# A vision tower's embedding stage: three patch tiles are issued ahead of the tables and the identity, the tables are awaited a tile later, and the next stage's loads go out two tiles sooner

## The chip, the cores and the metric

The kernel runs on one core of a Trainium2 chip. The metric is the device time of one execution in microseconds; lower is better. TensorE multiplies matrices, VectorE, ScalarE and GpSimd work on elements, and SyncE issues DMA transfers. Each engine has a queue of its own that it works off in order, and they wait for each other on semaphores.

## The reference

The reference is a tower of four transformer layers over a patch embedding, for 32 images of 3 x 96 x 96. The change touches the embedding alone, which computes this (the rest takes its output):

```python
patches = x cut into 36 patches of 3*16*16 = 768 values         # [32, 36, 768]
tokens = patches @ W_lin.T + b_lin                              # [32, 36, 256]
X = concatenate([class_token, tokens], axis=1) + position_embeddings   # [32, 37, 256]
```

This is the reference in short. Behind it come, four times, an attention and a feed-forward part with layer norms: attention with 16 heads, an int8 feed-forward, a decay attention, a fixed-point feed-forward, another attention, a mixture of experts, a latent attention and a quantised gated unit.

## The kernel before

The host program runs nine stages one behind the other (`tower`); `embed` is the first. Each stage is a block with one program for each engine, and a barrier of all engines stands between two stages (`Stage.clear`). The weights and small vectors of stages lie in two areas each that alternate, so the loads of stage 2 (`next_loads`, with the semaphore `next_sem`) can run while stage 1 works; they go to the odd areas, stage 1's own tables to the even ones.

**Tiles.** Three images make a tile of R = 111 rows (37 tokens each), so there are NT = 11 tiles, numbered 0 to 10. Patches of a tile lie as 768 values over 128 partitions and nf = 6 chunks, [128, 6, 111], 333 KB. The whole input has room on the core (`all_patches`), so loads of patches wait for nothing.

**Split matmul.** Patches and weights are split in a high part (rounded on ScalarE, `xp[0]`, `wp[0]`) and a low part (the rest, on VectorE, `xp[1]`, `wp[1]`); high x high, low x high and high x low are summed. With 6 chunks that is 18 matmuls a tile (`split_matmul`, line 155). The parts of a tile have three buffers (SPLITS), so ScalarE's high part of tile t waits for TensorE's tile t - 3; the sums have four banks (BANKS), so TensorE's tile t waits for the write of X of tile t - 4.

**Order on the queues.** It is written out by hand. SyncE issues the weights and tile 0 in thirds, the patches of tile 1 (line 192), the five tables (line 193, `load_next`: rowmask, tok_add, tok_pos, clips, identity) and tiles 2 to 10 (line 195). ScalarE: weights and tile 0 by thirds (208, 210), then the high parts (214), at the end a sigmoid of clips. VectorE: the low parts of the thirds (222, 224), then for each tile its low part (234) and from tile 2 on the write of X of tile t - 2 (`add_tables`, line 228: sums x rowmask + tok_add). Ahead of the first X, behind low part 2, it waits for all tables, adds tok_pos to tok_add (237) and casts the identity to bf16 (238). GpSimd fills two small constants, waits on the semaphore `low` and issues the seven loads of the next stage (line 202): L_wqkv of 768 KB, L_wo of 256 KB and five small ones, 1.23 MB. `low` counts 3 with tile 0 and one more with each tile, so 8 is the low part of tile 5.

Of the kernel before, what the change touches and what calls it, by code (L numbers as in the profile page):

```python
# [24 lines left out]
NT = -(-B // PER)  # L25
# [18 lines left out]
def after(eng, sem, n):  # L44

    if not isinstance(n, int) or n > 0:
        eng.wait_ge(sem, n)
# [83 lines left out]
def load_next(sp, loads, sem):  # L131
    for dst, src in loads:
        sp.dma_start(dst, src).then_inc(sem, 16)
# [11 lines left out]
def cols(ap, n, w):  # L145
    return ap.rearrange("p (n w) -> p n w", n=n, w=w)


def split_matmul(core, out, left, right, first, last):

    passes = [(a, b) for a in range(len(left)) for b in range(len(right)) if a + b < 2]
    for n, (a, b) in enumerate(passes):
        mm = core.nc.tensor.matmul(out, left[a], right[b], start=first and n == 0, stop=last and n == len(passes) - 1)  # L155
    return mm
# [3 lines left out]
def embed(core, weights, tables, mine, next_loads, next_sem):  # L160

    nc, X = core.nc, core.X  # L170
    nf = 6
    SPLITS = 3
    BANKS = 4
    with ExitStack() as stack:
        st = Stage(core, stack, "embed")
        sb = lambda n, s, d=F32: stack.enter_context(nc.sbuf_tensor(n, s, d))
        patches = sb("all_patches", [128, NT, nf, R])
        xp = [sb("patches_high", [128, SPLITS, nf, R], F32R), sb("patches_low", [128, SPLITS, nf, R], F32R)]
        wp = [sb("projection_high", [128, nf, D], F32R), sb("projection_low", [128, nf, D], F32R)]
        THIRDS = [slice(0, 2), slice(2, 4), slice(4, 6)]  # L180
        w_in = [st.sem(f"w_in{n}") for n in range(len(THIRDS))]
        first_in = [st.sem(f"first_in{n}") for n in range(len(THIRDS))]
        patches_in = [st.sem(f"patches_in{t}") for t in range(1, NT)]
        high, low, w_high, w_low, y_ps, y_done, added = st.sems("high low w_high w_low y_ps y_done added")
        wl, wl_dram = cols(weights["tok_w"], nf, D), cols(core.dram["tok_w"], nf, D)
        with nc.Block() as block:
            @block.sync
            def _(sp):
                for n, c in enumerate(THIRDS):
                    sp.dma_start(wl[:, c], wl_dram[:, c]).then_inc(w_in[n], 16)  # L190
                    sp.dma_start(patches[:, 0, c], core.dram["patches"][0][:, c]).then_inc(first_in[n], 16)
                sp.dma_start(patches[:, 1], core.dram["patches"][1]).then_inc(patches_in[0], 16)
                load_next(sp, tables, mine[0])
                for t in range(2, NT):
                    sp.dma_start(patches[:, t], core.dram["patches"][t]).then_inc(patches_in[t - 1], 16)

            @block.gpsimd
            def _(pool):
                nc.gpsimd.memset(core.nhalf[:, :], -0.5)
                nc.gpsimd.memset(core.eps[:, :], LN_EPS)  # L200
                pool.wait_ge(low, 8)
                load_next(pool, next_loads, next_sem)

            @block.scalar
            def _(act):
                for n, c in enumerate(THIRDS):
                    act.wait_ge(w_in[n], 16)
                    nc.scalar.activation(wp[0][:, c], wl[:, c], ACT.Copy).then_inc(w_high, 1)
                    act.wait_ge(first_in[n], 16)
                    nc.scalar.activation(xp[0][:, 0, c], patches[:, 0, c], ACT.Copy).then_inc(high, 1)  # L210
                for t in range(1, NT):
                    act.wait_ge(patches_in[t - 1], 16)
                    after(act, y_ps, t - SPLITS + 1)
                    nc.scalar.activation(xp[0][:, t % SPLITS], patches[:, t], ACT.Copy).then_inc(high, 1)
                act.wait_ge(mine[0], mine[1])
                nc.scalar.activation(core.sig[:], weights["clips"], ACT.Sigmoid)

            @block.vector
            def _(dve):
                for n, c in enumerate(THIRDS):  # L220
                    dve.wait_ge(w_high, n + 1)
                    nc.vector.tensor_tensor(wp[1][:, c], wl[:, c], wp[0][:, c], ALU.subtract).then_inc(w_low, 1)
                    dve.wait_ge(high, n + 1)
                    nc.vector.tensor_tensor(xp[1][:, 0, c], patches[:, 0, c], xp[0][:, 0, c], ALU.subtract).then_inc(low, 1)

                def add_tables(t):
                    dve.wait_ge(y_ps, t + 1)
                    nc.vector.scalar_tensor_tensor(
                        X[:R, t, :], core.bank(t % BANKS)[:R, 0:D], weights["rowmask"], weights["tok_add"],
                        ALU.mult, ALU.add).then_inc(y_done, 1)  # L230

                for t in range(1, NT):
                    dve.wait_ge(high, t + 3)
                    nc.vector.tensor_tensor(xp[1][:, t % SPLITS], patches[:, t], xp[0][:, t % SPLITS], ALU.subtract).then_inc(low, 1)
                    if t == 2:
                        dve.wait_ge(mine[0], mine[1])
                        nc.vector.tensor_tensor(weights["tok_add"], weights["tok_add"], weights["tok_pos"], ALU.add).then_inc(added, 1)
                        nc.vector.tensor_copy(core.identb[:, :], core.ident[:, :])
                        dve.wait_ge(added, 1)
                    if t >= 2:  # L240
                        add_tables(t - 2)
                add_tables(NT - 2)
                add_tables(NT - 1)

            @block.tensor
            def _(pe):
                for t in range(NT):
                    if t:
                        pe.wait_ge(low, t + 3)
                    after(pe, y_done, t - BANKS + 1)  # L250
                    for c in range(nf):
                        if t == 0 and c % 2 == 0:
                            pe.wait_ge(w_low, c // 2 + 1)
                            pe.wait_ge(low, c // 2 + 1)
                        mm = split_matmul(core, core.bank(t % BANKS)[:R, 0:D], [x[:, t % SPLITS, c, :] for x in xp],
                                          [x[:, c, :] for x in wp], c == 0, c == nf - 1)
                    mm.then_inc(y_ps, 1)
        st.clear()
# [3075 lines left out]
```

## Time and profile before

| | us |
|---|---|
| median of three runs | 1080.83 (1077.96 to 1081.02) |
| the profiled execution | 1086.38 |
| its span, first to last instruction | 1084.6 |
| the embedding stage in it: first matmul, last X | 5.36, 37.16 |
| first matmul of the next stage | 38.41 |

TensorE is busy 84% of the span, VectorE 56%, ScalarE 49%, GpSimd 31%; the mean granted clock of TensorE is 0.893. Times in a timeline are from the span's start. "PEclk" is the share of full clock that TensorE was granted. Matmuls are pipelined, so their durations overlap.

### The profile page before, as it was taken

To read this page: it belongs to the slowest core of one execution; us is meant where nothing else is said; L and a number is where in the kernel's file an instruction comes from. 1 tells how busy PE (TensorE), PEld (TensorE's weight loads), DVE (VectorE), ACT (ScalarE), POOL (GpSimd) and SP (SyncE) were. 2 spreads that over 40 slices of the span, in tenths; PEclk is the share of its full clock that TensorE was granted. 3 is DMA by queue.
4 is the path that set the end of the run, shared out by engine and by line. 5 is a ranking of instruction groups with operands and counts; after the bars stand their busy time and mean duration, and the time that the engine had idled before them with its cause. 6 is when DMAs were issued, how large, how long until landed. Compare 5 with 4: busy or idle time off the path is not lost. (4 is left out here: it accounts for less than half of the span.)

```text
span 1084.6 us, 26194 instructions
## 1 busy us (share of the span) xinstructions
PE 912.9 (84%) x10336; PEld 676.5 (62%) x10336; DVE 603.9 (56%) x1295; ACT 530.5 (49%) x948; POOL 336.7 (31%) x433
## 2 busy tenths in 40 slices
PE   6889958499999799878996399999688999998566
PEld 6778725377777557657885144444467777777424
DVE  4565656666666379765663624232564464433476
ACT  3345538566656289744452165554223333442346
POOL 1211320545543100021322325442364453432102
PEclk9999968799999889888997599999799998998885
DMA  6200030200000100001103952323210000000001
GB/s 220 87 2 2 4 112 10 83 1 3 0 0 1 42 6 1 1 4 46 35 23 102 404 159 48 49 41 57 66 77 3 2 2 3 3 2 2 1 1 45
DMA packets 24595, 47.40 MB, mean 44 GB/s; under 512 B 4752, under 2 KB 16390, under 8 KB 23843
## 3 DMA queue, kind: packets, MB, share of 16 engines
q1 hardware_dynamic: 20147, 39.09, 10.5%
q0 software_dynamic: 4336, 6.74, 3.3%
q8 instruction: 80, 1.31, 0.5%
q14 instruction: 32, 0.26, 0.1%
HBM read 38.35 MB, written 7.47 MB: 42 GB/s over the span
## 5 line engine op out<-in xcount | busy, mean ns | idle before, releaser
L2883 PE MATMUL psum<-L2f_EW,weights_even 128*64 x176 | 82.3, 611 | 0.5 <-ACT weights_even L2571 0.3
L2884 PE MATMUL psum<-L2f_W,weights_even 128*64 128x512 f32 x176 | 82.3, 611 | 0.0
L2525 POOL DMA_INDIRECT expert_sums<-weights_even,L2f_target x20 | 36.7, 1833 | 75.0 <-DVE weights_even L2767 65.8
L1096 PE MATMUL psum<-L_cT,weights_odd 128*128 128x222 f32 (+1 forms) x192 | 48.3, 385 | 13.3 <-DVE L_by_sin L983 11.3
L2780 DVE TENSOR_TENSOR weights_even<-psum,weights_even 128x512 f32<-128x512 f32 x22 | 15.2, 691 | 72.9 <-PE psum L2884 70.9
L2352 PE MATMUL psum<-weights_even,L1f_H 128*111 128x256 f32 x176 | 47.2, 426 | 7.8 <-DVE L1f_H L2279 7.8
L915 ACT ACTIVATE L_U<-psum 128x592 f32<-128x592 f32 x32 | 21.2, 664 | 62.5 <-PE psum L1147 62.5
L443 ACT ACTIVATE L_PT<-psum 101x296 f32<-101x296 f32 x64 | 27.0, 421 | 49.0 <-PE psum L650 49.0
L2883 PEld LDWEIGHTS psum<-L2f_EW,weights_even 128*64 128x64 f32 x176 | 22.8, 139 | 43.7 <-issue 43.7
L2579 ACT ACTIVATE L2f_W<-L2f_EW 128x1024 f32 x44 | 46.3, 1052 | 6.5 <-PE psum L2884 5.9
L1096 PEld LDWEIGHTS psum<-L_cT,weights_odd 128*128 128x128 f32 x192 | 36.0, 212 | 18.7 <-issue 14.9
L2352 PEld LDWEIGHTS psum<-weights_even,L1f_H 128*111 128x111 f32 x176 | 34.9, 201 | 19.3 <-DVE L1f_H L2279 9.7
L384 POOL TENSOR_TENSOR L_rs<-L_mv,ln_eps 111x2 f32<-111x2 f32 (+1 forms) x12 | 3.0, 253 | 138.9 <-DVE L_mv L543 132.1
L983 DVE TENSOR_TENSOR L_by_cos<-psum,vectors_odd 128x444 f32<-128x444 f32 (+1 forms) x48 | 27.0, 563 | 33.9 <-PE psum L1096 31.9
L1170 PE MATMUL psum<-weights_odd,L_OT 128*111 128x256 f32 x176 | 41.8, 392 | 0.7 <-ACT L_OT L931 0.5
L2932 PE MATMUL psum<-L2f_EW,weights_even 128*64 x176 | 41.6, 379 | 0.0
L2933 PE MATMUL psum<-L2f_W,weights_even 128*64 128x256 f32 x176 | 41.6, 379 | 0.0
L155 PE MATMUL psum<-L1a_W_high,L1a_xT_high 128*111 128x512 f32 x88 | 39.1, 444 | 1.7 <-DVE L1a_xT_low L1420 1.7
L650 PE MATMUL psum<-ident,L_P 101*101 101x101 f32 x256 | 37.0, 268 | 1.9 <-ACT L_PT L443 1.2
L2334 PE MATMUL psum<-L1f_XT,weights_even 128*128 128x333 f32 (+1 forms) x128 | 37.1, 436 | 1.3 <-ACT L1f_XT L2148 0.7
L2932 PEld LDWEIGHTS psum<-L2f_EW,weights_even 128*64 128x64 f32 x176 | 24.0, 137 | 21.9 <-issue 12.3
L1170 PEld LDWEIGHTS psum<-weights_odd,L_OT 128*111 128x111 f32 x176 | 31.0, 181 | 8.6 <-issue 1.4
(506 smaller groups left out, 2655.8 us busy)
## 6 DMA issues: line engine op xcount, KB each, us to landing
L2f_EW<-experts SPq DMA_DIRECT2D x24, 512.0 KB, 13.6
weights_even<-L_w SPq DMA_DIRECT2D x4, 1024.0 KB
all_patches<-patches SPq DMA_DIRECT2D x10, 333.0 KB, 7.9
expert_sums<-L_blank SPq DMA_DIRECT2D x1, 1184.0 KB
weights_odd<-L_wo SPq DMA_DIRECT2D x1, 1024.0 KB
expert_rows<-X SPq DMA_DIRECT2D x5, 192.0 KB
expert_sums<-X SPq DMA_DIRECT2D x5, 192.0 KB
weights_even<-tok_w SPq DMA_DIRECT2D x3, 256.0 KB, 3.9
```

The costliest lines, as they stand in the source:

```text
L155: mm = core.nc.tensor.matmul(out, left[a], right[b], start=first and n == 0, stop=last and n == len(passes) - 1)
L650: mm = nc.tensor.transpose(core.bank(PTB)[:PR, 128 * i:128 * i + PR], P[:PR, s % 2, 2 * cq:2 * cq + 2].rearrange("p e k -> p (e k)")[:, 0: ...
L1096: mm = nc.tensor.matmul(bank[:, h * NC2:h * NC2 + width(u)], wu[:, (2 * g + h) * 128:(2 * g + h + 1) * 128], cT[:, u % 2, n // 4, 0:width( ...
L1170: mm = nc.tensor.matmul(core.bank(M2)[:R, 0:D], OT[:, c, first:first + R], wo[:, c, :], start=c == 0, stop=c == 7)
L2334: mm = nc.tensor.matmul(core.bank(bank)[:, 0:k * R], w1[:, kk, c * 128:(c + 1) * 128], XT[:, kk, group_cols(t0, k)], start=kk == 0, stop=k ...
L2352: mm = nc.tensor.matmul(y_bank(t), H[:, c, t * R:(t + 1) * R], w2[:, c, :], start=False, stop=c == nf - 1 and (t % 2 == 1 or t == NT - 1))
L2525: nc.gpsimd.indirect_dma_start(sums[:, :], bass.IndirectOffsetOnAxis(ap=target[:, j:j + 1], axis=0), Y[:, j % 2, :], None, compute_op=ALU. ...
L2579: nc.scalar.activation(W1[:, part], EW[:, owns[j], part], ACT.Copy).then_inc(sem, 1)
L2883: nc.tensor.matmul(core.bank(bank)[PAIR[0], :], xsT[:, j % 2, c, PAIR[0]], own, start=c == 0, stop=c == KD - 1)
L2884: mm = nc.tensor.matmul(core.bank(bank)[PAIR[1], :], xsT[:, j % 2, c, PAIR[1]], cols(W1[:, part], KD, NF)[:, c], start=c == 0, stop=c == K ...
L2932: nc.tensor.matmul(core.bank(5)[PAIR[0], 0:D], left[:, PAIR[0]], own, start=c == 0, stop=c == 3)
L2933: mm = nc.tensor.matmul(core.bank(5)[PAIR[1], 0:D], left[:, PAIR[1]], cols(W1[:, DOWN], 4, D)[:, c], start=c == 0, stop=c == 3)
```

## The change

SyncE issues the patches of tiles 1 to 3 ahead of the tables, then tiles 4 to 10. VectorE waits for the tables behind the low part of tile 3 instead of tile 2, and then writes X of tiles 0 and 1 one behind the other. GpSimd waits for `low` at 6 (the low part of tile 3) instead of 8 (tile 5).

```diff
--- before.py
+++ after.py
@@ -189,16 +189,16 @@
                 for n, c in enumerate(THIRDS):
                     sp.dma_start(wl[:, c], wl_dram[:, c]).then_inc(w_in[n], 16)
                     sp.dma_start(patches[:, 0, c], core.dram["patches"][0][:, c]).then_inc(first_in[n], 16)
-                sp.dma_start(patches[:, 1], core.dram["patches"][1]).then_inc(patches_in[0], 16)
-                load_next(sp, tables, mine[0])
-                for t in range(2, NT):
+                for t in range(1, NT):
+                    if t == 4:
+                        load_next(sp, tables, mine[0])
                     sp.dma_start(patches[:, t], core.dram["patches"][t]).then_inc(patches_in[t - 1], 16)
 
             @block.gpsimd
             def _(pool):
                 nc.gpsimd.memset(core.nhalf[:, :], -0.5)
                 nc.gpsimd.memset(core.eps[:, :], LN_EPS)
-                pool.wait_ge(low, 8)
+                pool.wait_ge(low, 6)
                 load_next(pool, next_loads, next_sem)
 
             @block.scalar
@@ -232,12 +232,13 @@
                 for t in range(1, NT):
                     dve.wait_ge(high, t + 3)
                     nc.vector.tensor_tensor(xp[1][:, t % SPLITS], patches[:, t], xp[0][:, t % SPLITS], ALU.subtract).then_inc(low, 1)
-                    if t == 2:
+                    if t == 3:
                         dve.wait_ge(mine[0], mine[1])
                         nc.vector.tensor_tensor(weights["tok_add"], weights["tok_add"], weights["tok_pos"], ALU.add).then_inc(added, 1)
                         nc.vector.tensor_copy(core.identb[:, :], core.ident[:, :])
                         dve.wait_ge(added, 1)
-                    if t >= 2:
+                        add_tables(0)
+                    if t >= 3:
                         add_tables(t - 2)
                 add_tables(NT - 2)
                 add_tables(NT - 1)
```

On SyncE, from the last third of tile 0's patches on (all_patches 128x666 is a whole tile, the five rows of line 133 are the tables). Before:

```order
L191 DMA all_patches<-patches 128x222
L192 DMA all_patches<-patches 128x666
L133 DMA vectors_even<-rowmask 111x1
L133 DMA vectors_even<-tok_add 111x256
L133 DMA vectors_even<-tok_pos 111x256
L133 DMA vectors_even<-clips 128x2
L133 DMA ident<-identity 128x128
L195 DMA all_patches<-patches 128x666 x9
```

and now:

```order
L191 DMA all_patches<-patches 128x222
L195 DMA all_patches<-patches 128x666 x3
L133 DMA vectors_even<-rowmask 111x1
L133 DMA vectors_even<-tok_add 111x256
L133 DMA vectors_even<-tok_pos 111x256
L133 DMA vectors_even<-clips 128x2
L133 DMA ident<-identity 128x128
L195 DMA all_patches<-patches 128x666 x7
```

Two patch tiles moved ahead of the five tables.

On VectorE, from the low part of tile 1 on (patches_low is a low part, line 237 the add of the tables, 238 the cast, 228 an X). Before:

```order
L234 TENSOR_TENSOR patches_low<-all_patches,patches_high 128x666 [waits embed_high] x2
L237 TENSOR_TENSOR vectors_even<-vectors_even 111x256 [waits weights_loaded_0]
L238 CAST identb<-ident 128x128
L228 SCALAR_TENSOR_TENSOR X<-psum,vectors_even 111x256 [waits embed_y_ps,embed_added]
L234 TENSOR_TENSOR patches_low<-all_patches,patches_high 128x666 [waits embed_high]
L228 SCALAR_TENSOR_TENSOR X<-psum,vectors_even 111x256 [waits embed_y_ps]
L234 TENSOR_TENSOR patches_low<-all_patches,patches_high 128x666 [waits embed_high]
L228 SCALAR_TENSOR_TENSOR X<-psum,vectors_even 111x256 [waits embed_y_ps]
```

and now:

```order
L234 TENSOR_TENSOR patches_low<-all_patches,patches_high 128x666 [waits embed_high] x3
L237 TENSOR_TENSOR vectors_even<-vectors_even 111x256 [waits weights_loaded_0]
L238 CAST identb<-ident 128x128
L228 SCALAR_TENSOR_TENSOR X<-psum,vectors_even 111x256 [waits embed_y_ps,embed_added]
L228 SCALAR_TENSOR_TENSOR X<-psum,vectors_even 111x256 [waits embed_y_ps]
L234 TENSOR_TENSOR patches_low<-all_patches,patches_high 128x666 [waits embed_high]
L228 SCALAR_TENSOR_TENSOR X<-psum,vectors_even 111x256 [waits embed_y_ps]
```

The low part of tile 3 moved ahead of the wait for the tables and of X of tile 0, and two X's stand together ahead of the low part of tile 4. On GpSimd the rows are the same, with another value in the wait ahead of line 133.

## Rows read from the trace of the kernel before

**Rows 1.** The page, its first line.

```profile
span 1084.6 us, 26194 instructions
```

**Rows 2.** Timeline of TensorE: start, duration, line, operation, [idle before <-releaser].

```profile
11.45 0.37 PE L155 MATMUL psum<-projection_high,patches_high 128*111 128x256 f32 x1 [1.41 <-DVE patches_low L234]
...
13.55 0.28 PE L155 MATMUL psum<-projection_high,patches_low 128*111 128x256 f32 x1
16.17 0.37 PE L155 MATMUL psum<-projection_high,patches_high 128*111 128x256 f32 x1 [2.34 <-DVE patches_low L234]
...
36.84 0.28 PE L155 MATMUL psum<-projection_high,patches_low 128*111 128x256 f32 x1
38.41 0.57 PE L592 MATMUL psum<-ident,X 111*128 111x111 f32 x4 [1.28 <-PEq L128]
```

**Rows 3.** Timeline of VectorE in the embedding stage.

```profile
16.03 0.42 DVE L237 TENSOR_TENSOR vectors_even<-vectors_even 111x256 f32<-111x256 f32 x1
16.36 0.22 DVE L238 CAST identb<-ident 128x128 bf16<-128x128 f32 x1
16.50 0.48 DVE L228 SCALAR_TENSOR_TENSOR X<-psum,vectors_even 111x256 f32<-111x256 f32 x1
16.90 0.84 DVE L234 TENSOR_TENSOR patches_low<-all_patches,patches_high 128x666 fp32r<-128x666 f32 x1
...
20.96 0.85 DVE L234 TENSOR_TENSOR patches_low<-all_patches,patches_high 128x666 fp32r<-128x666 f32 x1 [0.37 <-ACT patches_high L214]
22.26 0.49 DVE L228 SCALAR_TENSOR_TENSOR X<-psum,vectors_even 111x256 f32<-111x256 f32 x1 [0.44 <-PE psum L155]
...
37.16 0.48 DVE L228 SCALAR_TENSOR_TENSOR X<-psum,vectors_even 111x256 f32<-111x256 f32 x1 [1.63 <-PE psum L155]
```

**Rows 4.** Timeline of ScalarE: the high parts of tiles 2 to 4.

```profile
14.47 2.49 ACT L214 ACTIVATE patches_high<-all_patches 128x666 fp32r<-128x666 f32 x3 [3.96 <-DMA all_patches<-patches]
```

**Rows 5.** Timeline of the DMA issues of SyncE.

```profile
3.54 0.43 SPq L192 DMA_DIRECT2D all_patches<-patches  x1
...
5.20 1.83 SPq L133 DMA_DIRECT2D vectors_even<-clips  x1
...
7.55 4.90 SPq L195 DMA_DIRECT2D all_patches<-patches  x9
```

**Rows 6.** Windows: busy time of each engine, granted clock (PEclk), DMA share.

```profile
9.60:13.00 3.40, 1.99 (x17) 1.77 (x16) 0.85 (x1) 0.76 (x1) 0.00 (x0) 1.00 1.04 304
13.00:16.40 3.40, 1.06 (x9) 0.84 (x9) 1.14 (x3) 1.72 (x3) 0.00 (x0) 1.00 1.03 393
16.40:19.84 3.44, 3.44 (x18) 3.44 (x18) 2.49 (x6) 0.56 (x1) 0.00 (x0) 0.50 0.61 232
19.84:23.20 3.36, 3.36 (x30) 3.36 (x29) 1.91 (x4) 1.53 (x2) 1.04 (x2) 1.00 0.07 22
38.40:41.80 3.40, 2.70 (x11) 2.38 (x12) 3.39 (x3) 0.54 (x1) 3.40 (x2) 0.78 0.69 251
```

**Rows 7.** DMA, 18 to 21 us: queue, packets, MB, share of 16 engines.

```profile
q1 hardware_dynamic: 108, 0.23, 19.8%
```

**Rows 8.** DMA, 10 to 12 us: packets by size.

```profile
DMA packets 329, 0.63 MB, mean 315 GB/s; under 512 B 27, under 2 KB 134, under 8 KB 329
```

**Rows 9.** Timeline of GpSimd: first and last of seven load issues.

```profile
22.14 0.82 POOL L133 DMA_DIRECT2D weights_odd<-L_wqkv  x1 [21.27 <-DVE patches_low L234]
...
25.76 0.56 POOL L133 DMA_DIRECT2D vectors_odd<-head_parity  x1
```

**Rows 10.** DMA, 23 to 28.5 us: busy tenths in 40 slices, queue.

```profile
DMA  5000590359938989796997979998977353100000
...
q0 software_dynamic: 400, 1.23, 65.4%
```

**Rows 11.** DMA, 615 to 625 us: both queues.

```profile
q1 hardware_dynamic: 864, 3.15, 80.6%
q0 software_dynamic: 288, 0.79, 21.5%
```

## The prediction

> **What bounds the kernel now.** I read the time of the program first [rows 1], then the embedding stage engine by engine. The change touches nothing else, so its worth is by how many microseconds that stage ends earlier, provided that the next stage moves with it.
>
> The stage's own limit is TensorE. From 16.17 us it runs without a hole to its last matmul at 36.84 us [rows 2]. A tile is 18 matmuls, and the writes of X on VectorE show the pace: X of tile 3 starts at 22.26 us and X of tile 10 at 37.16 us [rows 3], 14.90 us for seven tiles, 2.13 us a tile. Ahead of that there are two holes: 1.41 us ahead of tile 1 (11.45 us) and 2.34 us ahead of tile 2 (16.17 us) [rows 2]. Both end on a low part from VectorE, that on a high part from ScalarE, and ScalarE waited for a DMA: 3.96 us for the patches of tile 2 [rows 4]. So patches are late. The queue says why: patch tile 1 is issued at 3.54 us, then come five small loads (rowmask, tok_add, tok_pos, clips, identity), among which SyncE stands 1.83 us at clips, and patch tile 2 goes out at 7.55 us only [rows 5].
>
> The second hole has a sequel. TensorE's granted clock is 1.00 from 13.00 to 16.40 us and 0.50 (1.2 instead of 2.4 GHz) from 16.40 to 19.84 us; in that stretch are 18 matmuls, against 30 in the next one of nearly that length [rows 6]. Ahead of the fall the engine had stood idle for 2.34 us. The earlier hole of 1.41 us lies in a stretch that stayed at 1.00.
>
> **What late patches mean.** From 18 to 21 us the only traffic is the rest of the patches. It takes 19.8% of 16 engines' time, so about three of them work, and they move 0.23 MB [rows 7]: a fifth or so of each tile is behind on three engines while the others are through. From 10 to 12 us the window holds 107 packets between 512 bytes and 2 KB (134 less 27), among them the table rows of 1 KB [rows 8]; 222 such rows take about 4.1 us at that pace, and this is what puts those three engines behind. An estimate by a rule stands for itself: the Trainium skill, DMA: Bandwidth & Descriptors, section "Why a DMA increments its semaphore by 16 and not by 1", says that a load is spread over the largest number of engines up to 16 that divides both row counts; for the 111 rows of tok_add and tok_pos that is 3. By the rule patch tile 4 waits in the changed kernel on those three; were the tables spread over all 16, it would land earlier than I say and the gain would be the 4.1 us below. The 19.8% speak for the three.
>
> **The change part by part.**
>
> Three patch tiles ahead of the tables. Nothing is added; two issues of some 0.45 us pass five others. Tile 1's own patches are issued as before, so tile 1 starts at 11.45 us again. Tiles 2 and 3 now follow it on the queue. Patch tiles land 0.86 us apart when the queue is full (three high parts of 0.76 us, each started on a landing, take 2.49 us together [rows 4]), so tile 2 is there by about 10.6 and tile 3 by 11.4 us, whatever tile 1 was late by. High parts then follow each other on ScalarE every 0.8 us, low parts every 0.8 us on VectorE, and low part 3 ends at about 13.1 us. TensorE takes tiles 1, 2 and 3 in one piece: tile 1 takes 2.38 us as before (11.45 to 13.83), two more take 2 x 2.13, end 18.1 us. X of tile 3 then starts at about 18.1 instead of 22.26 us: 4.1 us earlier. Of these 2.34 us are the hole and 1.7 us the half clock, which I take to stay at 1.00 since no hole is left ahead of it. Everything behind X of tile 3 goes at TensorE's pace in both kernels, so the gain is 4.1 us less whatever TensorE stands ahead of tile 4.
>
> The tables, now two tiles later. On VectorE low part 4 stands behind the add, the cast and two X's. The steps between their starts are 0.33, 0.14 and 0.40 us, the second X another 0.4 [rows 3]: 1.3 us. Tile 4 needs its low part to start by about 17.0 us, so the tables must be in by 15.7 us. No row shows their landing. They lie ahead of patch tile 2 now, which came at 14.47, and ahead of tile 4 later, so the latest is 14.47 + 2 x 0.86 = 16.2 us, which would cost 0.5 us; the earliest costs nothing. Since patch tile 2 still had its own 0.86 us of rows behind them, I take 15.4 us and nothing. TensorE does not wait for those X's: tile 4 needs X of tile 0 (16.4 us), four banks back.
>
> Patch tile 4. It stands exactly where tile 2 stood, behind all tables, with two more patch tiles ahead: 14.47 + 2 x 0.86 = 16.19 us. From high part 2 to TensorE's start of tile 2 passed 1.70 us (14.47 to 16.17), so tile 4 could start at 17.89 us, and TensorE is free for it at 11.45 + 3 x 2.13 = 17.84 us. Cost 0.05 us, which I leave out, but no margin. SyncE's stand at clips will be longer, as more lies ahead of it, but patch tile 4 would be issued at 8.5 us without more stall, and is wanted on its three engines at about 14.7: 6 us of cover.
>
> The next stage's loads. GpSimd now waits for low part 3 instead of low part 5. It issued 0.33 us after low part 5 (20.96 + 0.85 to 22.14 [rows 3, 9]), so it issues at about 13.4 us, and nothing on its queue behind the seven issues is wanted before the stage's end. Nobody gains: in the trace the loads are issued by 26.32 us and the traffic is over at 28 us, ten before the next stage's first matmul at 38.41 us [rows 2, 9, 10]. But now they meet the patches. They are 1.23 MB and took 65.4% of 5.5 us on 16 engines, 3.6 us each [rows 10]; L_wqkv is 768 KB of it, 2.3 us. Their traffic starts 1.4 us after the issue (the row of forty slices of 0.14 us in [rows 10] fills from the fifth, 23.55 us, to the 36th): at 14.8 us, just when the three engines that are behind come to patch tile 4 (16.19 less 0.86 and a landing). The cost lies between 0 (the patches keep their turn) and 3.6 us (all goes ahead). Where both queues had work, between 615 and 625 us, the hardware queue kept 80.6% and the software queue 21.5% [rows 11]: they share. Tile 4 has eight rows on each such engine, L_wqkv eight of 0.29 us; I take five of these in between, 1.4 us, an estimate nearer to sharing than to either end. Patch tile 5 has, by then, perhaps 2.8 of the 3.6 us in between: 16.19 + 0.86 + 2.8 = 19.85 us, TensorE at 21.55 us, against 17.84 + 1.4 + 2.13 = 21.37: 0.2 us more. Tile 6 comes at 21.5 us at the latest (3.6 us in between), wanted at 22.0, and TensorE takes 2.13 us a tile against 0.86, so none behind it is late.
>
> Sum: 4.1 - 0 - 0 - 1.4 - 0.2 = 2.5 us. The profiled execution took 1086.38 us (span 1084.6), 0.5% over the median of the runs, so its like would be 1083.9 us, and the median 1080.83 goes to 1078.3 us. A hole of 1.4 us is as long as the one that left the clock at 1.00.
>
> The Trainium skill, DMA: Bandwidth & Descriptors, section "Queues, rings and completion order", says that each engine goes round-robin between queues a packet at a time. By it all eight rows of L_wqkv may slip in between the eight of patch tile 4, 2.3 us, and the sum would be 1.8 us.
>
> **Rivals.**
>
> No collision: the early loads arrive a little after the three engines have passed patch tile 4, or wait their turn. For it: 14.8 against 14.7 us is a close race, and the hardware queue kept most at 615 us. Gain 4.1 us, or 3.6 with late tables: 1076.8 us.
>
> Collision and a clock fall: patch tile 4 lands 2.3 us late, TensorE stands about as long as it did ahead of tile 2, and the half clock follows again for 1.7 us. For it: the fall after 2.34 us [rows 6]. Gain 4.1 - 2.3 - 1.7 = 0.1: 1080.7 us.
>
> Slower: the early loads shut the patches out on the three engines until they are through, small loads included; their traffic fills 23.55 to 27.95 us of the trace, 4.4 us. It decides from the point where tile 4's patches land after 16.2 + 4.1 = 20.3 us. Then tile 4 starts 4.4 us late, and with the clock 1.7 more: 6.1 - 4.1 = 2.0 us slower, 1082.8 us. Against it: [rows 11].
>
> The stage ends earlier and the end does not: the next stage's clock falls otherwise. From 38.40 to 41.80 us it is 0.78 of full [rows 6]; one such fall more costs 1.7 us. Nothing waits on an absolute time there, so I give it little. 1080.8 us.
>
> **How the numbers follow.** Partial collision 0.42, none 0.27, collision with clock 0.14, shut out 0.06, gain lost downstream 0.11. A measurement of this kernel can tell 0.3%, 3.2 us, from no change; the forecast is just inside it. Faster by more takes most of the second case, and the light end of the first (collision under 0.9 us), 0.37 in all; slower by more only the worst of the fourth and of the last, 0.04; within, 0.59. The range goes from the 4.1 us, 1076.7, less 1 us for the spread of the runs (1077.96 to 1081.02 in three), 1075.7, to the clock case, 1080.7, and nearly as much, 1081.5. The likeliest case alone has 1077.5 to 1079.6.
>
> **What would show it.** In the changed profile: ScalarE without a DMA wait between tiles 1 and 3, TensorE whole from 11.45 to 18.1 us and the clock at 1.00 there; then one hole ahead of tile 4, ended by a low part that waited for patches (right: 1.0 to 1.8 us, and a few tenths ahead of tile 5); GpSimd's first load at 13.4 us. A hole of under 0.3 us is the first rival; one that ends on the VectorE add, a wait for tables. I am wrong if the distance from TensorE's first matmul to X of tile 10 shrinks by less than 1.2 or more than 3.3 us, or if the span does not follow it.

## The result and the profile after

The changed kernel takes 1076.87 us in the median of 12 runs, against 1081.21 us for the kernel before in 12; the ratio is 0.9953 with a 95% interval of 0.9934 to 0.9972. That is faster by 0.47% (0.28 to 0.66%), 5.1 us by the ratio; the two medians lie 4.34 us apart. The forecast of 1078.3 us was 1.4 us too high, and the range of 1075.7 to 1081.5 holds the median. But the way there was that of the first rival, "no collision" (1076.8 us): no hole stands ahead of tile 4.

| | before | predicted | after |
|---|---|---|---|
| median, us | 1080.83 then, 1081.21 with 12 runs | 1078.3 | 1076.87 |
| TensorE starts tile 1 | 11.45 | 11.45 | 10.26 |
| TensorE at full clock, from | 9.6 (and not from 16.4 to 19.84) | as before, without the fall | 13.2 |
| VectorE's add of the tables | 16.03 | 15.4 | 15.07 |
| high part of tile 4 | 16.2 | 17.6 | 15.64 |
| X of tile 4 starts | 24.38 | | 20.31 |
| X of tile 10 starts | 37.16 | 34.7 | 33.10 |

The span of the changed kernel's profiled execution (first line of the page) is 1075.5 us:

```profile
span 1075.5 us, 26194 instructions
```

Its TensorE timeline answers to [rows 2]:

```profile
7.59 0.52 PE L155 MATMUL psum<-projection_high,patches_high 128*111 128x256 f32 x1 [0.74 <-DVE patches_low L224]
...
13.24 0.28 PE L155 MATMUL psum<-projection_high,patches_low 128*111 128x256 f32 x1
...
34.34 0.57 PE L593 MATMUL psum<-ident,X 111*128 111x111 f32 x4 [1.28 <-PEq L128]
```

From 7.59 us on there is no hole in it; [rows 2] had two. The steps between matmuls are 0.21 us up to 13.24 us and 0.12 from there. The windows (busy time, granted clock in the third column from the end) answer to [rows 6]:

```profile
9.60:13.00 3.40, 3.40 (x18) 3.40 (x17) 1.77 (x3) 0.88 (x2) 0.00 (x0) 1.00 0.66 197
13.00:16.40 3.40, 3.40 (x30) 3.40 (x29) 1.42 (x5) 0.76 (x1) 2.97 (x5) 1.00 0.99 316
16.40:19.80 3.40, 3.40 (x31) 3.40 (x30) 3.18 (x6) 1.53 (x3) 1.20 (x3) 1.00 1.04 407
```

18 matmuls stand in the first, 30 and 31 in the others. The clock column says 1.00 in all three, but the spacing says half clock in the first: ahead of the first rise the column is no evidence, and this text goes by the spacing there. In the trace before, the steps become 0.12 us at 9.6 us. The fall at 16.40 us of [rows 6] is gone.

VectorE, the answer to [rows 3]:

```profile
12.24 0.85 DVE L234 TENSOR_TENSOR patches_low<-all_patches,patches_high 128x666 fp32r<-128x666 f32 x1 [1.63 <-ACT patches_high L214]
15.07 0.43 DVE L237 TENSOR_TENSOR vectors_even<-vectors_even 111x256 f32<-111x256 f32 x1 [1.98 <-DMA ident<-identity]
...
15.55 0.87 DVE L228 SCALAR_TENSOR_TENSOR X<-psum,vectors_even 111x256 f32<-111x256 f32 x2
...
20.31 0.48 DVE L228 SCALAR_TENSOR_TENSOR X<-psum,vectors_even 111x256 f32<-111x256 f32 x1 [0.41 <-PE psum L155]
...
33.10 0.48 DVE L228 SCALAR_TENSOR_TENSOR X<-psum,vectors_even 111x256 f32<-111x256 f32 x1 [1.63 <-PE psum L155]
```

It waited 1.98 us for the tables, ahead of the add, while TensorE worked on. X of tile 10 starts at 33.10 us instead of 37.16, 4.06 us sooner, and the next stage's first matmul at 34.34 instead of 38.41 us. ScalarE, the answer to [rows 4]:

```profile
8.10 1.61 ACT L214 ACTIVATE patches_high<-all_patches 128x666 fp32r<-128x666 f32 x2 [0.23 <-DMA all_patches<-patches]
11.44 0.76 ACT L214 ACTIVATE patches_high<-all_patches 128x666 fp32r<-128x666 f32 x1 [1.73 <-DMA all_patches<-patches]
15.64 1.61 ACT L214 ACTIVATE patches_high<-all_patches 128x666 fp32r<-128x666 f32 x2 [3.44 <-DMA all_patches<-patches]
18.25 0.76 ACT L214 ACTIVATE patches_high<-all_patches 128x666 fp32r<-128x666 f32 x1 [1.00 <-PE psum L155]
```

Patch tile 1 came at 8.1 us, tile 3 at 11.4 (ScalarE waited 1.73 us for it) and tile 4 at 15.6 us; the last row is the first high part that waits for TensorE. SyncE, the answer to [rows 5]:

```profile
3.54 1.38 SPq L195 DMA_DIRECT2D all_patches<-patches  x3
...
6.75 1.92 SPq L133 DMA_DIRECT2D vectors_even<-clips  x1
8.71 1.64 SPq L133 DMA_DIRECT2D ident<-identity  x1
10.39 3.28 SPq L195 DMA_DIRECT2D all_patches<-patches  x7
```

It stands 1.92 us at clips and 1.64 at the identity, and patch tiles 4 to 10 go out at 10.39 us. Last, GpSimd's first load and the DMA queues from its issue to 17.5 us, and from there to 17.8 us:

```profile
13.42 0.82 POOL L133 DMA_DIRECT2D weights_odd<-L_wqkv  x1 [12.55 <-DVE patches_low L234]
```

```profile
q1 hardware_dynamic: 629, 1.36, 99.3%
```

```profile
q1 hardware_dynamic: 39, 0.09, 74.9%
q0 software_dynamic: 6, 0.04, 30.4%
```

The loads were issued at 13.42 us as predicted (13.4). In the 4.1 us behind it the hardware queue alone moved rows (99.3% of 16 engines); the software queue's first rows stand at 17.5 us, when patch tile 4 had long landed.

### The profile page after: what moved, and what is told of

Its sections match the earlier page's. It is cut to its first block and busy times, and to the rows that moved or that the text cites. A ratio compares the mean times of both kernels' runs of the same rounds, so it can differ in the third digit from the quotient of the medians.

```text
span 1075.5 us, 26194 instructions
## 1 busy us (share of the span) xinstructions
PE 904.3 (84%) x10336; PEld 670.3 (62%) x10336; DVE 602.0 (56%) x1295; ACT 530.5 (49%) x948; POOL 336.6 (31%) x433
## 3 DMA queue, kind: packets, MB, share of 16 engines
q1 hardware_dynamic: 20147, 39.09, 10.6%
## 5 line engine op out<-in xcount | busy, mean ns | idle before, releaser
L2781 DVE TENSOR_TENSOR weights_even<-psum,weights_even 128x512 f32<-128x512 f32 x22 | 15.2, 692 | 73.0 <-PE psum L2885 71.0
L916 ACT ACTIVATE L_U<-psum 128x592 f32<-128x592 f32 x32 | 21.2, 664 | 61.9 <-PE psum L1148 61.9
L1097 PEld LDWEIGHTS psum<-L_cT,weights_odd 128*128 128x128 f32 x192 | 36.1, 213 | 19.3 <-issue 15.6
L2933 PEld LDWEIGHTS psum<-L2f_EW,weights_even 128*64 128x64 f32 x176 | 24.0, 137 | 21.9 <-issue 12.3
```

Of the source, the lines that this page charges most:

```text
L1097: mm = nc.tensor.matmul(bank[:, h * NC2:h * NC2 + width(u)], wu[:, (2 * g + h) * 128:(2 * g + h + 1) * 128], cT[:, u % 2, n // 4, 0:width( ...
L2933: nc.tensor.matmul(core.bank(5)[PAIR[0], 0:D], left[:, PAIR[0]], own, start=c == 0, stop=c == 3)
```

## Experiments

The measure is the start of X of tile 10 in one profiled execution ("last X"); the total carries 1 to 10 us from later stages. Where late patches set the end, last X repeats within 0.1 us (37.16, 37.21 and 37.21 us in three traces with the old order). Where they don't, it moves with the time at which TensorE's clock rises, and that differs between traces of one kernel: 9.6 and 12.6 us in the two of the kernel before. Such rise times are the first stretch that a trace records at full clock; the spacing of the matmuls agrees.

### The kernel before, once more

No edit.

> The kernel before, unchanged, once more. Both theories: the embedding stage (start of the last X) ends at 37.2 us again within 0.3 us and ratio 1.00. If the 2.8 us by which the second stage and the 3.4 us by which the eighth stage were shorter in the changed kernel's trace are chance of TensorE's clock, these two stages move by 1 to 4 us here too, between two traces of one kernel; if they come from the change, they stay as in the kernel before within 0.5 us.

Ratio 1.0002 (0.9972 to 1.0032). VectorE's timeline:

```profile
8.90 0.85 DVE L234 TENSOR_TENSOR patches_low<-all_patches,patches_high 128x666 fp32r<-128x666 f32 x1 [0.25 <-ACT patches_high L214]
15.50 0.85 DVE L234 TENSOR_TENSOR patches_low<-all_patches,patches_high 128x666 fp32r<-128x666 f32 x1 [5.75 <-ACT patches_high L214]
...
37.21 0.48 DVE L228 SCALAR_TENSOR_TENSOR X<-psum,vectors_even 111x256 f32<-111x256 f32 x1 [1.63 <-PE psum L155]
```

Last X at 37.21 us, 0.05 us from the 37.16 of [rows 3]. Low part 1 starts at 8.90 us here and at 10.54 us in the first trace of the same kernel: when patch tile 1 lands differs from trace to trace, and TensorE's earlier tile 1 in the changed kernel isn't owed to the change. It doesn't matter to the end, since low part 2 starts at 15.50 us all the same (15.26 in the first trace).

Between the first matmuls of two fixed places in the eighth stage (latent attention), windows of the kernel before, of the changed one and of this run:

```profile
785.01:1021.75 236.74, 206.53 (x3662) 173.13 (x3663) 117.58 (x235) 78.61 (x159) 103.90 (x155) 0.92 0.03 12
```

```profile
778.62:1011.90 233.28, 200.30 (x3662) 168.68 (x3662) 117.86 (x235) 78.65 (x159) 103.78 (x155) 0.95 0.04 12
```

```profile
787.07:1023.85 236.78, 206.22 (x3663) 173.10 (x3663) 117.88 (x235) 78.66 (x159) 103.74 (x155) 0.92 0.03 12
```

236.74, 233.28 and 236.78 us, with a granted clock of 0.92, 0.95 and 0.92 and the same work on the other engines. By the expectation this is the outcome of an effect of the change: the eighth stage stayed within 0.5 us. The other traces speak against it. That stretch, whose code is the same in all, took 239.41 us (clock 0.92) with the new order, early loads and padded tables, and 226.81 us (0.97) with the old order, late loads, padded tables and a warm-up; in the seven traces with early loads it took 231.58 to 239.41 us, in the six with late ones 226.81 to 236.78. It goes with TensorE's clock and shows no relation to the loads.

The second stage is less clear. From its first matmul to the third stage's it took 110.71 us before, 111.61 in this run and 107.95 in the changed kernel. Windows of its first 6 us, before and changed:

```profile
38.41:44.41 6.00, 5.30 (x20) 4.65 (x20) 3.91 (x4) 1.32 (x3) 5.33 (x6) 0.72 0.83 319
```

```profile
34.34:40.34 6.00, 5.28 (x44) 4.54 (x44) 1.15 (x4) 2.74 (x7) 5.34 (x6) 1.00 0.82 324
```

In the kernel before the clock falls there for 3.4 us, which costs some 1.7 us; in the changed kernel it doesn't. Of the traces with late loads five of six have that fall, of those with early loads one of seven, and the whole second stage took 109.40 to 111.61 us with late loads and 106.77 to 110.68 with early ones. So a worth of a microsecond or two of the early loads downstream is possible; no run here separates it from chance.

### The loads alone, back and forth

In all four the edit is the value that GpSimd waits for. First the kernel before with the new value:

```diff
-pool.wait_ge(low, 8)
+pool.wait_ge(low, 6)
```

> The kernel before with the next stage's loads alone going out at the low part of tile 3 (17.7 us) instead of tile 5. Theory that the loads cost nothing to TensorE: last X starts at 37.2 us as before. Rival, that they collide with late patches: a hole in TensorE of 0.5 to 2 us ahead of tile 5 or 6.

Last X at 37.21 us: the earlier loads alone neither bring nor cost the stage anything. The one execution took 1083.44 us, which tells nothing about the total.

The changed kernel with the old value:

```diff
-pool.wait_ge(low, 6)
+pool.wait_ge(low, 8)
```

> The changed kernel with the next stage's loads back at the low part of tile 5. Theory, that these loads neither helped nor hurt at the low part of tile 3: last X at 33.1 us and the same ratio as the changed kernel, 0.995 to 0.997. Rival, that part of the gain downstream comes from loads that are out of the way sooner: ratio 0.998 to 1.000 and a second stage 2 to 4 us longer than in the changed kernel's trace.

Last X at 33.19 us, 0.09 from the changed kernel. TensorE's start of tile 4:

```profile
17.98 0.37 PE L155 MATMUL psum<-projection_high,patches_high 128*111 128x256 f32 x1 [0.48 <-DVE patches_low L234]
```

Here the clock rose at 11.7 us, and TensorE, through with tile 3 sooner than in the changed kernel, stood 0.48 us for patch tile 4, whose high part began at 16.28 us. It starts tile 4 at 17.98 us, against 17.99 in the changed kernel. Ratio 0.9974 (0.9941 to 1.0007). The two expectations for the ratio (0.995 to 0.997, and 0.998 to 1.000) both lie in this interval, so the total leaves open whether the early loads are worth a microsecond or two downstream. In the embedding they are worth nothing.

The changed kernel with the loads as early as they go, behind tile 0:

```diff
-pool.wait_ge(low, 6)
+pool.wait_ge(low, 3)
```

> The changed kernel with the next stage's loads going out behind the low part of tile 0 (at about 9 us instead of 13.42). Theory A, that the software queue's rows start only when most engines have drained the hardware queue: its traffic still starts at 16 to 17.5 us, patch tile 4 lands at 15.6 and the last X stays at 33.1 us. Theory B, that they start about 4 us behind their issue, come what may: traffic from 13 us on, patch tile 4 is 1.5 to 3 us later, a hole of 1 to 2.5 us ahead of tile 4 and the last X at 34 to 36 us.

Neither theory as written: the traffic began 1.5 us behind the issue, not at 16 us and not 4 us later. And here the collision came. GpSimd's issue, then the queues from 10.3 to 12.3 us, then VectorE:

```profile
8.79 0.82 POOL L133 DMA_DIRECT2D weights_odd<-L_wqkv  x1 [7.92 <-DVE patches_low L224]
```

```profile
q0 software_dynamic: 72, 0.44, 81.2%
q1 hardware_dynamic: 204, 0.14, 21.2%
```

```profile
9.80 2.67 DVE L234 TENSOR_TENSOR patches_low<-all_patches,patches_high 128x666 fp32r<-128x666 f32 x3 [1.34 <-ACT patches_high L214]
19.64 0.43 DVE L237 TENSOR_TENSOR vectors_even<-vectors_even 111x256 f32<-111x256 f32 x1 [7.17 <-DMA ident<-identity]
```

The software queue took 81.2% of the engines and the hardware queue was left with 21.2%, with the tables among its rows. VectorE waited 7.17 us for them; the add is at 19.64 instead of 15.07 us, patch tile 4 at 19.82 instead of 15.64. TensorE's start of tile 4:

```profile
21.80 0.56 PE L155 MATMUL psum<-projection_high,patches_high 128*111 128x256 f32 x1 [4.40 <-DVE patches_low L234]
```

Behind this hole of 4.40 us TensorE ran at half clock until 27.9 us. Last X at 39.7 us: 6.6 us later than in the changed kernel. It is the way of the prediction's rival "Slower", the patches shut out and the clock down behind them. (This kernel and the next were executed once, so their totals tell nothing.)

The changed kernel with the loads behind tile 2:

```diff
-pool.wait_ge(low, 6)
+pool.wait_ge(low, 5)
```

> The changed kernel with the loads going out behind the low part of tile 2, at about 11 us: after SyncE's stand of 8.71 to 10.35 us has ended and patch tiles 4 on are being issued. In the changed kernel the loads' rows moved first 4.1 us after the issue (13.42 to 17.5), with the issue at 8.79 us only 1.5 us after it. Theory A, that the loads' rows get in only where an engine has no hardware-queue rows waiting: they start at 16 to 17.5 us here too and the last X stays at 33.1 us. Theory B, that an engine takes turns as soon as both have rows: start at 12.5 us, tables or patch tile 4 late by 1.5 to 4 us, last X at 34.5 to 37 us.

Issued at 12.06 us. The queues from 12 to 16.1 us, and ScalarE:

```profile
q1 hardware_dynamic: 661, 1.34, 101.5%
```

```profile
15.95 1.58 ACT L214 ACTIVATE patches_high<-all_patches 128x666 fp32r<-128x666 f32 x2 [4.26 <-DMA all_patches<-patches]
19.03 0.76 ACT L214 ACTIVATE patches_high<-all_patches 128x666 fp32r<-128x666 f32 x1 [1.50 <-DMA all_patches<-patches]
21.35 0.76 ACT L214 ACTIVATE patches_high<-all_patches 128x666 fp32r<-128x666 f32 x1 [1.56 <-DMA all_patches<-patches]
```

Theory A held as to when: no software row moved for 4.1 us. Then patch tiles 6 and 7 were late (waits of 1.50 and 1.56 us for a DMA), inside the lead that TensorE's queue had. Last X at 33.23 us.

One pattern stands over the kernels whose loads meet hardware-queue traffic, from the issue of L_wqkv to its first rows, with the hardware queue's share of the engines between (the times of its packets over 16 engines' time, which can pass 100%):

| kernel | issue, us | hardware queue's share | lag, us |
|---|---|---|---|
| changed, loads back | 19.41 | 16.9% | 1.5 |
| before, loads alone | 18.13 | 34.7% | 1.5 |
| changed, loads behind tile 0 | 8.79 | 39.2% | 1.5 |
| tables of 112 rows | 12.99 | 104.1% | 3.4 |
| 112 rows and warm-up | 12.04 | 103.5% | 3.9 |
| changed | 13.42 | 99.3% | 4.1 |
| changed, loads behind tile 2 | 12.06 | 101.5% | 4.1 |
| warm-up | 12.43 | 101.6% | 4.4 |

Where the hardware queue left most engines idle the software rows began in 1.5 us, as they did with an empty hardware queue (22.14 to 23.6 us in the kernel before); where it filled them, in 3.4 to 4.4 us. Why they stay out isn't shown.

### The order of issues alone

```diff
-sp.dma_start(patches[:, 1], ...)
-load_next(sp, tables, mine[0])
-for t in range(2, NT):
+for t in range(1, NT):
+    if t == 4:
+        load_next(sp, tables, mine[0])
```

> The kernel before with SyncE's order alone changed (patch tiles 1 to 3 ahead of the tables); VectorE still awaits the tables behind the low part of tile 2. Theory that order and wait belong together: low part 3 stands behind the tables, which land at 15.0 us, so TensorE gets tile 3 at about 17.3 us (15.07 + add, cast, X of tile 0 = 0.9, low part 0.85 and 0.1 to start), where it would be free at 15.85: a hole of 1.0 to 1.5 us, last X at 34.3 us, or 36 us if the clock falls too. Rival, that order alone gives all: 33.1 us.

Ratio 0.9968 (0.9935 to 1.0002), last X at 34.04 us. VectorE:

```profile
9.34 1.71 DVE L234 TENSOR_TENSOR patches_low<-all_patches,patches_high 128x666 fp32r<-128x666 f32 x2 [0.98 <-ACT patches_high L214]
14.94 0.43 DVE L237 TENSOR_TENSOR vectors_even<-vectors_even 111x256 f32<-111x256 f32 x1 [3.90 <-DMA ident<-identity]
...
15.81 0.84 DVE L234 TENSOR_TENSOR patches_low<-all_patches,patches_high 128x666 fp32r<-128x666 f32 x1
...
34.04 0.48 DVE L228 SCALAR_TENSOR_TENSOR X<-psum,vectors_even 111x256 f32<-111x256 f32 x1 [1.63 <-PE psum L155]
```

Low part 3 (15.81 us) stands behind tables awaited for 3.90 us, and TensorE had a hole of 0.63 us ahead of tile 3, less than the 1.0 to 1.5 expected. It starts tile 3 at 16.71 instead of 15.84 us. So of the 4.06 us the order brought 3.1 and the later wait 0.9 us, in one trace each.

### Tables of 112 rows

```diff
-("rowmask", R, 1, 1), ("tok_add", R, D, 1), ("tok_pos", R, D, 1)
+("rowmask", 112, 1, 1), ("tok_add", 112, D, 1), ("tok_pos", 112, D, 1)
```

The arrays get one row of zeros, and the writes of X still read 111 rows of them (not shown in the cut).

> The changed kernel with rowmask, tok_add and tok_pos padded from 111 to 112 rows. Theory, that 111 rows put these tables on three DMA engines: with 112 they go over sixteen, take 0.7 us instead of 4, SyncE's stands of 1.92 and 1.64 us go, VectorE no longer waits for the tables at 13.1 us (add by 13.2 instead of 15.07), ScalarE has patch tile 4 by about 12 instead of 15.64 us. TensorE is already without a hole from 7.59 us, so the last X stays at 33.1 us and the ratio at that of the changed kernel. Rival, that the tables are slow by their small rows: add at 15 us as before.

VectorE and SyncE of this kernel:

```profile
11.81 0.85 DVE L234 TENSOR_TENSOR patches_low<-all_patches,patches_high 128x666 fp32r<-128x666 f32 x1 [0.22 <-ACT patches_high L214]
12.58 0.42 DVE L237 TENSOR_TENSOR vectors_even<-vectors_even 112x256 f32<-112x256 f32 x1
...
34.27 0.48 DVE L228 SCALAR_TENSOR_TENSOR X<-psum,vectors_even 111x256 f32<-111x256 f32 x1 [1.63 <-PE psum L155]
```

```profile
6.93 0.58 SPq L133 DMA_DIRECT2D vectors_even<-clips  x1
```

The add follows low part 3 with no wait, and clips is issued in 0.58 us instead of 1.92. One row more took the backlog away; small rows, the rival, are as many as before. The last X, though, is at 34.27 us, 1.2 us later than expected: TensorE has no hole from 10.6 us but stands at half clock until 15.23 us (13.2 in the changed kernel), its steps being 0.21 us up to there. Ratio 0.9973 (0.9950 to 0.9997).

> The kernel before, its order unchanged, with the tables padded to 112 rows and nothing else. Theory, that the three-engine tables and not their place in the order made patch tile 2 late: it is there by about 10.5 instead of 14.47 us, the hole of 2.34 us ahead of tile 2 shrinks below 0.5 us and the last X is at 33 to 34.3 us (as the clock rises at 10 to 15 us). Rival, that the issues and small rows ahead of patch tile 2 cost the time: high part of tile 2 at 13 us or later, last X at 36 us or later.

The kernel before with this edit alone. ScalarE, and TensorE's start of tile 1:

```profile
8.76 0.76 ACT L214 ACTIVATE patches_high<-all_patches 128x666 fp32r<-128x666 f32 x1 [1.35 <-DMA all_patches<-patches]
10.46 1.61 ACT L214 ACTIVATE patches_high<-all_patches 128x666 fp32r<-128x666 f32 x2 [0.94 <-DMA all_patches<-patches]
```

```profile
10.46 0.37 PE L155 MATMUL psum<-projection_high,patches_high 128*111 128x256 f32 x1 [0.43 <-DVE patches_low L234]
```

Patch tile 2 is there at 10.46 instead of 14.47 us [rows 4], in the old order. TensorE's last hole is the 0.43 us ahead of tile 1. Last X at 32.04 us, below the expected 33 to 34.3: 5.1 us sooner than before and 1.1 us sooner than with the reordering. But here the clock was full from 10.2 us; with the same tables and the new order it rose at 15.2 us and last X was at 34.27, and such differences stand between traces of one kernel too. So the padding is worth 2.9 to 5.1 us in the stage, as the clock falls out, and whether it brings more than the reordering (4.06) isn't shown. Nor is it by the totals: ratio 0.9969 (0.9941 to 0.9997) here, 0.9953 (0.9934 to 0.9972) for the changed kernel. The Trainium skill, DMA: Bandwidth & Descriptors, section "Why a DMA increments its semaphore by 16 and not by 1", gives the largest number up to 16 that divides the row counts of both sides: 3 for 111, 16 for 112. These two runs agree: patch tile 2 came 4.0 us sooner with 112 rows.

### TensorE warmed up

```diff
+nc.vector.memset(warm[:], 0.0).then_inc(warm_set, 1)      # VectorE, first
+pe.wait_ge(warm_set, 1)                                   # TensorE, first
+for n in range(18):
+    nc.tensor.matmul(core.bank(4)[:, 0:D], warm[:, 0:128], warm[:], start=True, stop=True)
```

The lines that set up `warm` and its semaphore are left out of this cut.

> The changed kernel with 18 matmuls of a zeroed bf16 tile (results unused) on TensorE ahead of tile 0, from about 1 to 5 us. Theory, that TensorE's clock rises sooner when the engine was busy sooner: full clock by 9.6 us or sooner instead of 13.2, tiles 0 to 2 faster by 1 to 3 us; then patch tile 4, whose high part starts at 15.64 us, sets tile 4's start at 17.35 instead of 17.98 us, so the last X is at 32.5 us, 0.6 us sooner, and a hole of up to 1.2 us stands ahead of tile 4. Rival, that the rise doesn't depend on it: 33.1 us, or later if the zero matmuls hold up tile 0.

TensorE's first row, and its start of tile 4:

```profile
1.05 4.02 PE L253 MATMUL psum<-warm 128*128 128x256 bf16 x18 [1.05 <-DVE warm L222]
```

```profile
17.61 0.38 PE L155 MATMUL psum<-projection_high,patches_high 128*111 128x256 f32 x1 [0.49 <-DVE patches_low L237]
```

The zero matmuls end 0.2 us before tile 0 can start, and the clock is full from 6.4 us. As expected the limit moves to patch tile 4: a hole of 0.49 us, and last X at 32.83 us (expected 32.5). Ratio 0.9929 (0.9893 to 0.9965), which overlaps the changed kernel's.

> The changed kernel with both: tables padded to 112 rows, and 18 zero matmuls ahead of tile 0. Theory, that the stage's end is set by two things, when TensorE's clock rises and when patch tile 4 and the tables are in, and that each experiment alone took one away (with 112 rows the add went from 15.07 to 12.58 us but the clock rose at 15.23 us and the last X was at 34.27; with the warm-up the clock rose at 6.41 us but ScalarE had patch tile 4 at 15.91 us and the last X was at 32.83): with both TensorE goes without a hole at full clock from tile 1, which starts at 9.8 to 10.6 us, and the last X is at 31.5 to 32.3 us, ratio 0.991 to 0.995. Rival, that something else holds the stage: last X at 32.8 us or later.

Both edits. Windows, and the last X:

```profile
9.60:13.00 3.40, 3.40 (x29) 3.40 (x30) 2.96 (x6) 1.29 (x3) 0.95 (x2) 1.00 1.05 338
13.00:31.00 18.00, 18.00 (x153) 17.83 (x151) 9.77 (x15) 6.38 (x9) 3.22 (x6) 1.00 0.39 144
```

```profile
31.09 0.48 DVE L231 SCALAR_TENSOR_TENSOR X<-psum,vectors_even 111x256 f32<-111x256 f32 x1 [1.63 <-PE psum L155]
```

29 matmuls in the first window, against 18 in the changed kernel. TensorE runs whole from 9.50 us, and the last X is at 31.09 us, 2.0 us ahead of the changed kernel, 6.1 of the one before, and 3.2 of the one with padded tables and no warm-up (34.27). Ratio 0.9924 (0.9884 to 0.9964).

> The kernel before with padded tables and warm-up, the old order of issues and waits. Theory: with both of these the order no longer matters, last X at 31.5 to 32.8 us, within 0.5 us of the same with the new order. Rival: the tables' 0.7 us and five issues of 0.5 us ahead of patch tile 2 still cost 1 us or more against it.

Last X at 32.44 us, in the expected range but 1.35 us behind the new order, which is the rival's "1 us or more". Most of that need not be the order: the clock fell from 8.3 to 11.75 us here, behind a hole of 1.24 us within tile 0, ahead of its second third, and 3.4 us at half clock cost up to 1.7. Patch tile 2 came at 10.44 us, 1.5 us later than with the new order (8.93), but ahead of TensorE's need. Ratio 0.9901 (0.9875 to 0.9927). It and the kernel with the new order both beat the kernel before; its interval lies wholly below the changed kernel's (0.9934 to 0.9972), that of the new order (0.9884 to 0.9964) overlaps it. Between the two the order is decided neither by the total nor, with a clock fall in one of two traces, by the stage.

## Why the prediction held, and where it missed

The forecast time was near and its range held, but by the prediction's own test of the stage it was wrong: the distance from TensorE's first matmul to X of tile 10 shrank from 31.80 to 27.84 us, by 3.96, and it had put 3.3 as the most. One term of its sum did that, the collision of the loads.

**The stage's limit.** Right. TensorE's pace of 2.13 us a tile carried the gain of the first tiles to the end: X of tile 4 4.07 us sooner, X of tile 10 4.06 us sooner, next stage 4.07 us sooner.

**Patch tiles 1 to 3 ahead.** Right on the holes, and on "4.1 us less whatever stands ahead of tile 4". The parts of it were off and cancelled: tile 1 started 1.2 us sooner by chance of a landing, and the clock rose at 13.2 instead of 9.6 us, so that TensorE took tile 0 and most of tile 1 at half speed. Tile 2's patches were there by 8.95 us, not 10.6, and ScalarE then waited 1.73 us for those of tile 3, where no wait was forecast; no hole came of it. The 0.86 us between landings isn't sure either: three high parts that had all their patches took 2.42 to 2.45 us in other traces, so the 2.49 us in [rows 4] are near ScalarE's own pace. That the clock would not fall at 16.4 us was right.

**Tables and patch tile 4.** Right: nothing for either, and "no margin". The tables' add came at 15.07 us (15.4 forecast), patch tile 4 at 15.64 us (16.19). In two kernels whose clock rose sooner TensorE stood 0.48 and 0.49 us for patch tile 4 and started tile 4 at 17.98 and 17.61 us, against 17.99 in the changed kernel. So an earlier clock would have brought the changed kernel little: behind TensorE's pace patch tile 4 was the next limit. The engine-count rule, by which 111 rows stay on three engines, was borne out by the padded tables.

**The next stage's loads.** This step failed. 1.4 us ahead of tile 4 and 0.2 ahead of tile 5 were charged, and nothing was paid. The term rested on a lag of 1.4 us from issue to traffic, taken from a place where the hardware queue was empty ([rows 9, 10]); with that queue full the lag was 4.1 us, and the traffic met only later patch tiles, which had time. That the two queues do collide was right, and larger than charged: with the loads issued at 8.79 us, where the hardware queue left most engines idle, it cost 6.6 us. The prediction had named the turn-taking of the Trainium skill (DMA: Bandwidth & Descriptors, "Queues, rings and completion order"), by which an engine goes round the queues that have work for it. Behind the first software rows the changed kernel agrees, as both queues moved from 17.8 to 20 us (software 69.6%, hardware 34.5%). From 13.42 to 17.5 us the trace shows the hardware queue alone; whether software rows were ready by then isn't shown. As a small misreading, the traffic in [rows 10] fills up to the 35th slice and not the 36th, so the rival "Slower" had 0.1 us too much.

**The total.** 2.5 us forecast; the stage gave 4.06, and the total 5.1 (3.0 to 7.1). The stage alone lies inside that interval. The profiled spans differ by 9.1 us, of which 5 come from later stages: 2.8 in the second and 3.4 in the eighth, where the clock was higher, with small losses between. "Nobody gains" from the early loads holds in the embedding; for the second stage it is open. The chance of 0.59 for "within 0.3%" went to the wrong side of the line by these 1.6 us.

## What to carry to other kernels

Look at the row counts of small loads before reordering around them: here tables of 111 rows held up everything behind them on their queue by some 4 us, and one row of zeros took that away, for about the same gain in the stage (2.9 to 5.1 us) as the reordering (4.06). When a transfer is moved earlier, ask what the other queue has pending at that moment, and take the lag from a stretch with the same backlog. Once the holes are gone, the start of the kernel is priced by when TensorE's clock rises, which differs from trace to trace; cheap matmuls while the first loads are under way brought it forward in all three kernels that had them.

## What the runs showed of the hardware

- From issue on GpSimd to first row, 1.5 us with a hardware queue at 17 to 39% of the engines, 3.4 to 4.4 us with it at 99 to 104%.
- With tables of 111 rows SyncE stands at an issue: at clips 1.83 us before [rows 5], 1.92 in the changed kernel (and 1.64 at the identity), 2.65 us at most in the others. With tables of 112 rows the issue of clips takes 0.43 to 0.58 us, and none of the five more than 0.71. That the depth of three engines' queues makes it stand fits this and isn't shown directly.
- Without a warm-up TensorE's clock was full from 9.6 to 15.2 us in ten traces with much the same start of work at 5.1 to 5.5 us; with 18 zero matmuls from 1.05 us on it was full from 4.9 to 6.4 us in three. Four traces have a hole of 2.34 to 4.40 us, and in each the clock fell to half during it or less than 1 us behind it. A hole of 1.24 us was followed by such a fall in one trace, one of 1.41 us was not in another.
